# Row maxima of an attention stage: one reduction cut in two, another moved ahead of a copy

## The diff under test

The reduction for the first four heads becomes two of two heads each, and each exponential waits for the count of maxima that its head needs (three per item instead of two). The reduction for the second four heads stays whole and is issued ahead of VectorE's copy of the turned half.

```diff
                 def exps(i, k):
-                    act.wait_ge(s["d_max"], 2 * i + k + 1)
                     if i >= 2:
                         act.wait_ge(s["d_rden"], i - 1)
                     if i >= 3:
                         act.wait_ge(s["d_pT_ps"], 2 * i - 5 + k)
                     for h in range(4):
+                        if k:
+                            act.wait_ge(s["d_max"], 3 * i + 3)
+                        else:
+                            act.wait_ge(s["d_max"], 3 * i + 1 + h // 2)
...
-                def maxima(i, k):
-                    pair = second_pair(i) if k else first_pair(i)
-                    dve.wait_ge(s["d_s_ps"], 4 * i + 2 * k + 2)
-                    dve.tensor_reduce(nmax3[:, i % 2, 4 * k:4 * k + 4].rearrange("p (j h) -> p j h", h=2),
-                                      ps[:, 2 * pair:2 * pair + 2, 0:256].rearrange("p j (h k) -> p j h k", k=T),
+                def maxima(i, first, tiles):
+
+                    pair = second_pair(i) if first >= 2 else first_pair(i)
+                    bank = 2 * pair + first % 2
+                    dve.wait_ge(s["d_s_ps"], 4 * i + first + tiles)
+                    dve.tensor_reduce(nmax3[:, i % 2, 2 * first:2 * first + 2 * tiles].rearrange("p (j h) -> p j h", h=2),
+                                      ps[:, bank:bank + tiles, 0:256].rearrange("p j (h k) -> p j h k", k=T),
                                       AX_X, ALU.max, negate=True).then_inc(s["d_max"], 1)
...
+                if (i := at(3)) is not None:
+                    maxima(i, 2, 2)
                 if (i := at(5)) is not None:
...
                     dve.tensor_copy(p3T[:, 0:4, :].rearrange("p h t -> p (h t)"),
                                     ps[:, 2 * first_pair(i), :]).then_inc(s["d_pT_dve"], 1)
-                if (i := at(3)) is not None:
-                    maxima(i, 1)
...
                 if (i := at(2)) is not None:
-                    maxima(i, 0)
+                    maxima(i, 0, 1)
+                    maxima(i, 1, 1)
```

## The program it belongs to

```python
for c in range(NUM_NOD):                      # 6 nodes
    q = ew[c, 0] * (nodes[in_q] @ We[eq] + be[eq])
    k = ew[c, 1] * (nodes[in_k] @ We[ek] + be[ek])
    v = ew[c, 2] * (nodes[in_v] @ We[ev] + be[ev])
    o = _mha(q, k, v, Wq[c], Wk[c], Wv[c], Wo[c])   # 8 heads of 16, softmax over 128 keys
    nodes[c] = act_w[c] * o + q
out = _layernorm(nodes[NUM_NOD - 1], ln_g, ln_b)    # then x = x + out
```

## Baseline

| | |
|---|---|
| median of 3 runs | 442.67 us (438.47 to 443.15) |
| profiled execution | 438.53 us, its span 436.7 us |
| TensorE busy | 358.9 us, 82% |
| VectorE busy | 328.7 us, 75% |
| ScalarE busy | 287.3 us, 66% |
| GpSimd busy | 270.2 us, 62% |
| all maxima reductions of this stage (L1305) | 96, 65.3 us |
| all exponentials (L959) | 384, 135.8 us, and 78.8 us reading accumulators |
| idle before exponentials, ended by the maxima | 19.8 us |

### One profiled run, no edit

One profiled execution on the slowest core, in us unless ns is written; L12 is line 12 of the kernel. 1 busy time (PEld: TensorE's weight loads), 2 busy tenths in 40 slices (PEclk: granted clock), 3 DMA queues, 4 the chain that ended last, 5 costly groups with the idle time before them and its releaser, 6 DMA issues. The chain is left out here.

```text
span 436.7 us, 10455 instructions
## 1 busy us (share of the span) xinstructions
PE 358.9 (82%) x3364; PEld 281.1 (64%) x3364; DVE 328.7 (75%) x1021; ACT 287.3 (66%) x1233; POOL 270.2 (62%) x224
## 2 busy tenths in 40 slices
PE   3559697979898979999526799999999999999871
PEld 1325363648887868888415577777777777777650
DVE  4678898985646887777661478888888888888875
ACT  2158796885244345555211589999999999999960
POOL 7958969610026667777661366666666666666673
PEclk9998898999998999999755589999999999999996
DMA  8905565300000000000000000000000000000000
GB/s 286 407 16 179 147 187 149 100 0 3 2 2 2 1 2 0 2 3 0 0 0 2 1 3 2 2 2 2 2 2 3 3 2 2 3 2 2 9 18 26
DMA packets 10901, 17.15 MB, mean 39 GB/s; under 512 B 736, under 2 KB 8032, under 8 KB 10720
## 3 DMA queue, kind: packets, MB, share of 16 engines
q1 hardware_dynamic: 10848, 16.49, 11.6%
HBM read 15.96 MB, written 0.52 MB: 38 GB/s over the span
## 5 line engine op out<-in xcount | busy, mean ns | idle before, releaser
L959 ACT ACTIVATE big_c<-ps,nmax 128x128 f32<-128x128 f32 x384 | 135.8, 367 | 19.8 <-DVE nmax L1305 19.8
L451 POOL TENSOR_TENSOR big_c<-big_c,rden 128x1024 f32<-128x1024 f32 x48 | 91.0, 1896 | 27.2 <-DVE rden L1318 27.2
L959 ACT ACTIVATION_READ_ACCUMULATOR big_c<-ps,nmax 128x1 f32 x384 | 78.8, 205 | 0.0
L1305 DVE TENSOR_REDUCE nmax<-ps 128x4 f32<-128x512 f32 x96 | 65.3, 681 | 3.7 <-PE ps L747 3.4
L845 ACT ACTIVATE big_c<-big_a,nmax 128x128 f32<-128x128 f32 x128 | 49.6, 389 | 15.0 <-DVE nmax L1027 14.7
L730 PE MATMUL ps<-ident,big_c 128*128 128x128 f32 x384 | 52.0, 279 | 7.0 <-ACT big_c L959 1.9
L730 PEld LDWEIGHTS ps<-ident,big_c 128*128 128x128 f32 x384 | 41.8, 142 | 19.0 <-issue 16.5
L459 POOL TENSOR_TENSOR big_b<-big_a,pair 128x256 f32<-128x256 f32 x48 | 29.4, 613 | 36.7 <-DVE big_a L1337 36.7
L527 PE MATMUL ps<-big_b,nodesT 128*128 128x512 f32 x64 | 35.9, 677 | 14.3 <-DVE big_b L1064 14.3
L1323 DVE COPY big_d<-ps 128x512 f32<-128x512 f32 x48 | 33.1, 689 | 13.2 <-PE ps L730 13.1
L747 PE MATMUL ps<-big_b,big_a 32*128 32x256 f32 x384 | 35.9, 441 | 4.8 <-issue 1.6
(11 more groups left out here) (174 smaller groups left out, 830.7 us busy)
## 6 DMA issues: line engine op xcount, KB each, us to landing
big_a<-in_fside SPq DMA_DIRECT2D x16, 512.0 KB, 4.4
wd<-in_wd SPq DMA_DIRECT2D x6, 512.0 KB, 5.8
wb<-in_wb SPq DMA_DIRECT2D x1, 2052.0 KB, 15.2
x_all<-in_x SPq DMA_DIRECT2D x1, 512.0 KB, 3.6
ctxT<-in_ctxT SPq DMA_DIRECT2D x1, 512.0 KB, 4.4
rows<-in_rows SPq DMA_DIRECT2D x1, 512.0 KB, 5.7
out<-wb SPq DMA_DIRECT2D x8, 64.0 KB, 1.6
wa<-in_wa SPq DMA_DIRECT2D x1, 320.0 KB, 4.8
```

The costliest lines, as they stand in the source:

```text
L451: pool.tensor_tensor(p3[:, i % 3, :, :], p3[:, i % 3, :, :], rden3[:, i % 2, :].unsqueeze(2).to_broadcast([T, H3, T]), ALU.mult).then_inc( ...
L959: act.activation(p3[:, i % 3, 4 * k + h, :], ps[:, bank, col:col + 128], ACT.Exp, bias=nmax3[:, i % 2, 4 * k + h:4 * k + h + 1], accum_out ...
L1305: dve.tensor_reduce(nmax3[:, i % 2, 4 * k:4 * k + 4].rearrange("p (j h) -> p j h", h=2), ps[:, 2 * pair:2 * pair + 2, 0:256].rearrange("p ...
```

## On the chip

The kernel now needs 1.6% less time.

| | before | with the change |
|---|---|---|
| median | 440.54 us (6 runs, 437.42 to 443.15) | 433.16 us (6 runs, 431.22 to 436.17) |
| ratio | | 0.9844, 95% interval 0.98 to 0.9888 |
| profiled execution | 438.53 us, span 436.7 us | 436.17 us, span 434.4 us |
| two turns of the last stage, median | 7.27 us | 7.08 us |
| 40 turns from the third group of transposes | 145.50 us (259.71 to 405.21) | 141.56 us (260.75 to 402.31) |

Ratios compare fast runs only, and the traced execution of the kernel with only the first maxima cut (447.01 us) is not one of them.

The account below looks back on a forecast made before the run. The prediction took two loops closing at a 3.65 us turn, with ScalarE nearly full, as the bound. Maxima 0.26 us earlier give 0.13 per turn; 48 x 0.13 = 6 us, hence 436.5 us, between 431 and 441.5.

Parts of the forecast that it names:

- two loops: Last stage: both close at the 3.65 us turn, one through copy and second maxima, one over two turns through the first maxima.
- the later copy: VectorE's copy behind the moved second maxima: ends about 0.4 us later, still ahead of the projections' end, so nobody should wait.
- half of what is gained counts: Loop over two turns through the first maxima: maxima 0.26 us earlier are worth 0.13 us per turn.
- the 0.26 us: First maxima: a two-head reduction takes 0.415 us against 0.68 for four heads, so the maxima come 0.26 us earlier.
- a way to end slower: Later copy or extra waits hold up scores on TensorE or ScalarE by 0.1 us per turn: 447 us; slower by over 1%: 0.06.

## Looking back

### Why the prediction was right, and which term was mis-sized

**Main cause.** The turn of the last stage fell from 3.638 to 3.539 us because two loops that closed at the same 3.64 us were both shortened. One goes, within a turn, from the transposes through VectorE's copy and the second maxima to the last four exponentials, which release the next transposes. The other goes, over two turns, from the transposes through projections, VectorE's work and the first maxima to all exponentials and the transposes after those. The change shortens both, and only that pays: with the first maxima cut alone the kernel took 1.0008 of the time before (0.996 to 1.0056), with the second maxima moved alone 1.0001 (0.9963 to 1.0039), with both 0.9844 (0.98 to 0.9888). The turns account for 3.8 us; the ratio gives 6.9 us in all, and the rest is not explained.

**Right: two loops, and what the move does.** The prediction said that the second maxima would fill VectorE's idle time and the later copy would hold nobody up. The copy ends 0.30 us later after the transposes than before (0.4 was forecast), VectorE still idles 0.57 us behind it before the projections end, and the fifth exponential follows ScalarE's copy with no wait.

**Right: half of what is gained counts.** The prediction divided the earlier maxima by two, because their loop takes two turns. One more operation, which put the maxima off by 0.20 us, lengthened the turn of the changed kernel from 3.54 to 3.64 us; bringing the maxima 0.17 us forward shortened it to 3.46. An engine's idle time does not tell whether an added operation is free: VectorE idled 0.5 us per turn, and the operation cost 0.10 all the same.

The Trainium skill, "Perfetto Trace Analysis", section "Optimizing Scalar/DVE Operations", says that where ScalarE or VectorE isn't saturated but makes other engines wait, breaking up instructions may let work be completed sooner. These runs agree only with a condition: cutting the maxima added 0.06 us of work (0.74 for 0.68) and gave nothing until the other loop was cut too.

**Mis-sized: the 0.26 us.** The prediction took the first maxima to come 0.26 us earlier, 0.13 per turn. The shorter reduction has the forecast length (0.414 us), but from its start to the first exponential it went from 0.72 to 0.53 us, 0.19 less, half of which is 0.095; the turn lost 0.099. The missing 0.08 lies behind the reduction: the change takes the wait for the maxima after the other waits of that exponential, and released that way it starts 0.11 to 0.13 us after the maxima end, before it 0.03 to 0.04. With nothing but this order altered, the kernel before went from 3.64 to 3.72 us per turn and took 1.0097 of its time (1.0053 to 1.0141). The change with the wait for the maxima first, and not repeated ahead of every head, went from 3.54 to 3.50: 0.14 below the 3.64 of the kernel before, as the prediction's 0.13 has it. So the step that was mis-sized is the release of the exponential, which the sum held unchanged.

The prediction also named a way to end slower: extra waits ahead of single exponentials. These cost nothing that shows, since the exponentials of a group still start 0.34 to 0.36 us apart; what cost 0.08 us was the order of the waits.

**The sum in time.** The forecast took 48 x 0.13 = 6 us off the 442.67 us known then and came to 436.5 us. Six runs put the kernel before at 440.54 and the change at 433.16; by the ratio the gain is 6.9 us (440.54 x 0.0156), with 4.9 to 8.8 as its interval. The trace shows 3.9 us in 40 steady turns (145.50 to 141.56), and the turns outside them bring nothing: from the first to the last transposes the stage went from 171.51 to 167.67 us, 3.8 less. That lies under the interval, and where the rest comes from stays open. What comes ahead of the stage varies from run to run: the eight profiles reach its first transposes at anything between 251.45 and 255.50 us, though no instruction ahead of it differs. The earliest has a granted TensorE clock of 0.95 in its first 100 us (the kernel before), the latest 0.86. It was partly luck that the forecast gain came close: a term a third too large stood against a total larger than the turns explain.

### What to carry to other kernels

In a pipelined loop follow each wait on the fullest engine back until it closes on itself and divide the time around by the turns it spans: the turn can't be shorter, and while that loop sets the turn, a saving in a loop over two turns is worth half. Where two loops close at the same period, test cuts together before any is dropped, since each alone gained nothing here. Where an instruction has several waits, look at the order in which they are taken: here it took back 0.08 of the 0.27 us that a shorter reduction had saved.

### What the runs showed of the hardware that was not expected

- Order of waits on ScalarE: with the wait for the maxima taken first, an exponential starts 0.03 to 0.04 us after the recorded end of the reduction that releases it, with this wait taken last 0.11 to 0.14, in nearly every turn of all eight traces. The Trainium skill, "Perfetto Trace Analysis", section "Identifying Dependency Chains", says that an instruction with several waits may have separate waiting instructions put ahead of it. It gives no cost for their order, and no trace here shows which of the waits the exponential itself carries.
- Recorded length is not pitch: with the change the exponentials' mean rose from 366 to 382 ns and that of the accumulator reads from 203 to 222 (260 to 400 us), while the exponentials of a group still started 0.34 to 0.36 us apart (334.45, 334.81, 335.15, 335.50 before; 333.37, 333.71, 334.06, 334.40 after). Only the last four of an item are recorded longer, 0.39 to 0.41 us instead of 0.36 to 0.37, and this holds in all five kernels in which the second maxima go ahead of the copy and in none of the other three. Why is not shown.
- Whole times go with the granted TensorE clock of the execution: of the 38 runs of the kernel before that were taken beside the experiments, those with a mean of 0.924 or more took 435.35 to 438.68 us, those with 0.913 or less 439.77 to 444.77 us. In all eight traces the clock was 1.00 in the steady turns, so as far as traced this spread arises outside them. No run sets the clock, so that it is the cause is not shown.
